# VectorE's product of new-key weight and RWKV value, placed behind the second gate-up product in a fused decoder-layer kernel

## The chip, the cores and the metric

One core of one Trainium2 chip runs the whole kernel. The metric is device time in microseconds (us). Engines are named as in the profile: PE is TensorE's matmul and PEld its weight load, DVE is VectorE, ACT is ScalarE, POOL is GpSimd, SP is SyncE.

## The reference

Input x is 32 items of 256 tokens by 256 channels, with a context of 77 rows for each item. Each item goes through three blocks, each followed by a residual and a layer norm:

```
k, v, r = (x mixed with x shifted by one token) @ Wk, Wv, Wr
for t: p = max(pp, u + k);  y = (e^(pp-p) aa + e^(u+k-p) v) / (e^(pp-p) bb + e^(u+k-p))
       aa, bb, pp = decayed state + the new key's weight times v (or times 1), new maximum
x1 = LN(x + (sigmoid(r) * y) @ Wo)
x2 = LN(x1 + cross-attention(x1, context))     # 16 heads of 16, RMS norm, rotary, softmax
out = LN(x2 + BitLinear(silu(BitLinear(x2, gate)) * BitLinear(x2, up), down))   # inner 1024
```

The product that the change moves is "the new key's weight times v", the input to the recurrence that gives aa.

## The kernel before, in words

All 32 items go through a software pipeline that is written out by hand: each engine has a function `body(s)` that lists its work for one step, and in step i the entry `s[k]` is item i - k. So one step does the newest item's key product and, on DVE, the RWKV values of item i - 2, the maxima of item i - 4 and the gate-up products of item i - 5. A steady step is one item. `schedule` writes out all steps one after the other; there is no loop left in the program, and every engine issues in exactly the order of its list. Steps are counted below as DVE's list counts them: 0 to 36. Engines meet only through semaphores, on which the helper functions wait.

What DVE's list (the last `body`) does around the change:

- `maxima(b, n)`, n from 0 to 7 (L1304): one reduction of 128x308 scores in PSUM to four row maxima. PE makes score n in `score` (L911), alternately in banks pb1 and pb0; score n from 2 on waits for maxima 0 to n - 2 to be done, as the bank must be free.
- `ffn_gate(b, u)`, u from 0 to 3 (L1241): hid = silu(gate) * up, 128x512. It waits for ACT's silu (`gate`, L695) and for PE's `up_product` (L1000, tile pu). PE's next up product waits for it (there is one bank pu), and so does ACT's silu two further on.
- `rwkv_v` (L1167): ev = -e_new * pv, 128x512, with v read from PSUM bank pv. It waits for `e_ready[0]` (ACT's exponential) and `kvr_ready[2]` (PE's value product), both of the step before.
- `rwkv_state_v` (L1192): the scan over ev that gives aa. It waits for `ev_ready`, the one semaphore that `rwkv_v` increments. POOL's `rwkv_num` (L580) waits for aa.
- `q_squares` (L1283), `ffn_hidden_max` (L1247), `rwkv_mix` (L1127), `q_scaled` (L1296), `k_squares` (L1289), the second scan `rwkv_max` (L1136) and `normalise` (L1311, L1313) come later in the same step, in this order; `normalise` waits for the attention output of PE (L956).

What PE's list does in the same stretch: `score` 4 and 5, `up_product` 1, `score` 6, `gate_product` 2, `score` 7, `maxima_transpose` (L918, waits for all eight maxima), `gate_product` 3, `up_product` 2, `shifted_halves` 0 (L931 and L936, waits for ACT's copy m_t of the transposed maxima, L719), `keys_values` (L891), `up_product` 3 (waits for gate-up product 2), `shifted_halves` 1, the next item's key product, and the attention products (L956).

ACT's list there: silu 2, the copy m_t (L719), silu 3, a table load (L625), `power_q` (L650, waits for `q_squares`), the softmax exponentials (L728), and later `power_k` (L650, waits for `k_squares`).

SP and POOL issue nothing in the moved step; `rwkv_v` is one DVE instruction and has no DMA. The bank pv that it reads is next written by `rwkv_out` on PE, which waits for `rw`, a product that depends on aa. The tile e_new is next written by ACT behind a wait for `rw`.

Of the kernel before, what the change touches and what calls it, by code (L numbers as in the profile page):

```python
# [45 lines left out]
def build(nc, x, xt, ctxt, vecs, wts, rope_q, rope_k, qnw, knw, wg, wu, wd, out):  # L46
# [3 lines left out]
    with st:  # L50
# [243 lines left out]
        def wait(eng, s, value):  # L294

            if not (isinstance(value, int) and value <= 0):
                eng.wait_ge(s, value)  # L297
# [787 lines left out]
        def _(dve):  # L1085
# [36 lines left out]
            def rwkv_mix(b, p, n):  # L1122

                dve.wait_ge(dx_ready, b + 1)
                wait(dve, kvr_ready[n], b)
                for g in range(G):
                    last = v.scalar_tensor_tensor(out=mix[:, n, g, :], in0=dx[:, g, :],  # L1127
                                                  scalar=vec[:, (0, 2, 1)[n], g:g + 1],
                                                  in1=x_t[p][:, g, 0:T], op0=ALU.mult, op1=ALU.add)
                last.then_inc(mix_ready, 1)  # L1130
# [32 lines left out]
            def rwkv_v(b):  # L1163

                dve.wait_ge(e_ready[0], b + 1)
                dve.wait_ge(kvr_ready[2], b + 1)
                v.scalar_tensor_tensor(out=ev[:, :, :], in0=e_new[:, :, :], scalar=-1.0,  # L1167
                                       in1=pv[:, :].rearrange("p (g t) -> p g t", g=G), op0=ALU.mult, op1=ALU.mult).then_inc(ev_ready, 1)
# [26 lines left out]
            def rwkv_den2(b):  # L1195

                dve.wait_ge(e_ready[3], b + 1)
                dve.wait_ge(den_ready, b + 1)
                wait(dve, newton_ready, b)
                v.scalar_tensor_tensor(out=den[:, :, :], in0=e_r[:, :, :], scalar=1.0, in1=den_cur[:, :, :],  # L1200
                                       op0=ALU.add, op1=ALU.mult).then_inc(den2_ready, 1)
# [32 lines left out]
            def ffn_gate(b, u):  # L1234

                j, nb = u // 2, u % 2
                dve.wait_ge(sil_ready, 4 * b + u + 1)
                dve.wait_ge(up_ready, 4 * b + u + 1)
                if u == 0:
                    wait(dve, hu_ready, 2 * b)  # L1240
                v.tensor_tensor(out=hid[:, j, nb * 512:(nb + 1) * 512], in0=gate_silu[:, u % 2, :], in1=pu[:, :], op=ALU.mult  # L1241
                                ).then_inc(h_ready, 1)

            def ffn_hidden_max(b, j):

                dve.wait_ge(h_ready, 4 * b + 2 * j + 2)
                v.tensor_reduce(out=hmax[:, j:j + 1], in_=hid[:, j, :], axis=AX, op=ALU.max, apply_absolute_value=True  # L1247
                                ).then_inc(hmax_ready, 1)

            def ffn_scale(b, n):  # L1250

                if n == 0:
                    dve.wait_ge(hmax_ready, 2 * b + 2)
                    for j in range(J):
                        last = v.tensor_scalar(hmax_clip[:, j:j + 1], hmax[:, j:j + 1], up_scale[:, j:j + 1], Q_EPS, ALU.mult, ALU.max)
                    last.then_inc(hscale_ready, 1)
                elif n == 1:
                    dve.wait_ge(hscale_ready, 3 * b + 1)
                    v.tensor_scalar(down_scale[:, :], hmax_clip[:, :], wd127[:, 2:3], None, ALU.mult)
                    v.reciprocal(hmax_rec[:, :], hmax_clip[:, :]).then_inc(hscale_ready, 1)  # L1260
                else:
                    dve.wait_ge(hscale_ready, 3 * b + 2)
                    wait(dve, hu_ready, 2 * b)
                    v.scalar_tensor_tensor(out=hid_scale[:, :], in0=hmax_rec[:, :], scalar=127.0, in1=up_scale,  # L1264
                                           op0=ALU.mult, op1=ALU.mult).then_inc(hscale_ready, 1)
# [14 lines left out]
            def q_squares(b):  # L1280
                dve.wait_ge(qcopy_ready, 2 * b + 1)
                wait(dve, qms_ready, b)
                v.tensor_reduce(out=qss[:, :], in_=qsq[:, :].rearrange("p (h d) -> p h d", d=DH), axis=AX, op=ALU.add  # L1283
                                ).then_inc(qss_ready, 1)

            def k_squares(b):
                dve.wait_ge(kcopy_ready, 3 * b + 1)
                wait(dve, kms_ready, b)
                v.tensor_reduce(out=kss[:, :], in_=ksq[:, :].rearrange("p (h d) -> p h d", d=DH), axis=AX, op=ALU.add  # L1289
                                ).then_inc(kss_ready, 1)  # L1290

            def q_scaled(b):
                dve.wait_ge(qrope_ready, 2 * b + 2)
                dve.wait_ge(qrs_ready, b + 1)
                wait(dve, qt_ready, b)
                v.tensor_tensor(out=qr[:, :, :].rearrange("p j (h d) -> p (j h) d", d=DH),  # L1296
                                in0=qab[:, :].rearrange("p (h d) -> p h d", d=DH),
                                in1=qrs[:, :, None].broadcast_to([P, J * HEADS, DH]), op=ALU.mult).then_inc(qr_ready, 1)

            def maxima(b, n):  # L1300
                j, g, part = n // 4, n // 2 % 2, n % 2
                dve.wait_ge(sc_ready, 8 * b + n + 1)
                c0 = part * HALF + g * HH
                v.tensor_reduce(out=m_pad[:, j, c0:c0 + HH],  # L1304
                                in_=pb[1 - n % 2][:, 0:4 * S].rearrange("p (h s) -> p h s", s=S),
                                axis=AX, op=ALU.max).then_inc(max_ready, 1)
# [15 lines left out]
            def body(s):  # L1322

                if s[4]: maxima(s[4][0], 3)
                if s[5]: ffn_gate(s[5][0], 0)
                if s[4]: maxima(s[4][0], 4)
                if s[4]: maxima(s[4][0], 5)
                if s[2]: rwkv_v(s[2][0])
                if s[4]: maxima(s[4][0], 6)
                if s[4]: maxima(s[4][0], 7)  # L1330
                if s[5]: ffn_gate(s[5][0], 1)
                if s[3]: q_squares(s[3][0])
                if s[5]: ffn_hidden_max(s[5][0], 0)
                if s[5]: ffn_gate(s[5][0], 2)
                if s[1]: rwkv_mix(s[1][0], s[1][1], 0)
                if s[1]: rwkv_mix(s[1][0], s[1][1], 1)
                if s[5]: ffn_gate(s[5][0], 3)
                if s[3]: q_scaled(s[3][0])
                if s[5]: ffn_hidden_max(s[5][0], 1)
                if s[3]: k_squares(s[3][0])  # L1340
                if s[5]: ffn_scale(s[5][0], 0)
                if s[2]: rwkv_den2(s[2][0])
                if s[5]: ffn_scale(s[5][0], 1)
                if s[2]: rwkv_state_v(s[2][0])
                if s[5]: ffn_scale(s[5][0], 2)
                if s[1]: rwkv_max(s[1][0])
                if s[4]: normalise(s[4][0], 0)
                if s[4]: normalise(s[4][0], 1)
                if s[1]: rwkv_z(s[1][0])
                if s[1]: rwkv_exponent(s[1][0], 1)  # L1350
                if s[2]: rwkv_output(s[2][0])
                if s[1]: rwkv_exponent(s[1][0], 0)
                if s[1]: rwkv_mix(s[1][0], s[1][1], 2)
                if s[4]: attention_residual(s[4][0], s[4][1])
                if s[1]: rwkv_exponent(s[1][0], 2)
                if s[4]: ln_stats(1, s[4][0])
                if s[4]: ln_aggregate(1, s[4][0])
                if s[5]: ffn_residual(s[5][0], 0, s[5][1])
                if s[2]: rwkv_residual(*s[2])
                if s[3]: maxima(s[3][0], 0)  # L1360
                if s[2]: ln_stats(0, s[2][0])
                if s[2]: ln_aggregate(0, s[2][0])
                if s[3]: maxima(s[3][0], 1)
                if s[4]: ffn_quantise(s[4][0], s[4][1], 0)
                if s[4]: ffn_quantise(s[4][0], s[4][1], 1)
                if s[4]: ffn_quantise(s[4][0], s[4][1], 2)
                if s[4]: ffn_quantise(s[4][0], s[4][1], 3)
                if s[1]: rwkv_r(s[1][0])
                if s[5]: ffn_residual(s[5][0], 1, s[5][1])
                if s[1]: rwkv_state_1(s[1][0])  # L1370
                if s[5]: ln_stats(2, s[5][0])
                if s[1]: rwkv_current(s[1][0])
                if s[3]: maxima(s[3][0], 2)
                if s[5]: ln_aggregate(2, s[5][0])
# [42 lines left out]
```

## Time and profile before

| | |
|---|---|
| median of 3 runs | 1139.47 us (1138.07, 1139.47, 1139.64) |
| profiled execution, own time | 1138.92 us |
| its span, first to last instruction | 1136.8 us |
| mean granted clock of PE | 0.962 |
| PE busy | 1011.5 us, 89%, 6434 instructions |
| PEld busy | 751.3 us, 66% |
| DVE busy | 955.0 us, 84%, 2310 instructions |
| ACT busy | 890.8 us, 78%, 1654 instructions |
| POOL busy | 637.2 us, 56%, 1148 instructions |
| DMA | 36.90 MB, mean 32 GB/s |

Busy time is the time in which the engine executed an instruction of its own; it includes no waits. PE's ends are modelled and its matmuls overlap, so its busy share is not its share of peak. "Idle before" in square brackets behind an instruction is the engine's idle time just ahead of it, with what ended it. Instructions that follow each other on DVE overlap by some hundredths of a us in these records: one is still writing while the next starts.

### The profile page before, as it was taken

How to read it: one execution, taken by the hardware profiler on the slowest of the kernel's cores; microseconds unless marked ns; L12 is line 12 of the kernel's file. 1: busy time of each engine (PE TensorE's matmuls, PEld its weight loads, DVE VectorE, ACT ScalarE, POOL GpSimd, SP SyncE). 2: the span in 40 equal slices, each digit the busy share in tenths (PEclk: the TensorE clock that was granted, in tenths of full speed). 3: DMA queues.
4: the chain of work that ended last, by engine and by line, in shares of the span. 5: the costliest groups of instructions: out<-in, count | busy, mean ns of one | idle time of the engine just before them, and what ended most of it. 6: DMA issues, size and time to landing. Idle time of an engine off the chain costs nothing. (4 is left out here: it accounts for less than half of the span.)

```text
span 1136.8 us, 21243 instructions
## 1 busy us (share of the span) xinstructions
PE 1011.5 (89%) x6434; PEld 751.3 (66%) x6466; DVE 955.0 (84%) x2310; ACT 890.8 (78%) x1654; POOL 637.2 (56%) x1148
## 2 busy tenths in 40 slices
PE   4549999999999999999999999999999999998774
PEld 3337677677777677677777767677777776676551
DVE  5666899989888999989889999989989999985543
ACT  4355788888888888888888888888888888886755
POOL 6654566565556666565556665555656665554300
PEclk8867999999999999999999999999999999998986
DMA  6000111111100111111101111111101111100000
GB/s 230 20 23 4 25 26 33 34 33 35 34 18 20 35 34 33 34 33 34 35 14 24 35 34 34 33 33 35 34 4 34 35 33 34 34 16 13 13 10 18
DMA packets 83109, 36.90 MB, mean 32 GB/s; under 512 B 54837, under 2 KB 82485, under 8 KB 82997
## 3 DMA queue, kind: packets, MB, share of 16 engines
q1 hardware_dynamic: 82997, 35.56, 11.6%
q8 instruction: 52, 0.85, 0.3%
q14 instruction: 60, 0.49, 0.1%
HBM read 24.62 MB, written 8.39 MB: 29 GB/s over the span
## 5 line engine op out<-in xcount | busy, mean ns | idle before, releaser
L510 POOL TENSOR_TENSOR veps<-mv,ln_eps 128x2 f32<-128x2 f32 x96 | 18.7, 195 | 268.5 <-DVE mv L1119 268.5
L956 PEld LDWEIGHTS pb<-v_blk,p_t 128*128 128x128 f32 (+1 forms) x1280 | 149.4, 193 | 9.7 <-ACT p_t L728 9.7
L956 PE MATMUL pb<-v_blk,p_t 128*128 128x51 f32 (+2 forms) x1280 | 152.7, 276 | 2.1 <-ACT p_t L728 2.1
L695 ACT ACTIVATE gate_silu<-pg,gu_scale 128x512 f32<-128x512 f32 x128 | 87.9, 687 | 56.8 <-PE pg L1000 54.5
L728 ACT ACTIVATE p_t<-pb 128x512 f32<-128x512 f32 x160 | 90.7, 587 | 44.5 <-PE pb L936 26.2
L1304 DVE TENSOR_REDUCE m_pad<-pb 128x4 bf16<-128x308 f32 x256 | 113.8, 466 | 7.8 <-PE pb L911 7.5
L1241 DVE TENSOR_TENSOR hid<-gate_silu,pu 128x512 f32<-128x512 f32 x128 | 87.2, 681 | 24.1 <-PE pu L1000 20.1
L625 ACT ACT_TABLE_LOAD x74 | 94.9, 1283 | 1.3
L1127 DVE SCALAR_TENSOR_TENSOR mix<-dx,vec,x_t 128x256 f32<-128x256 f32 x192 | 89.9, 524 | 6.5 <-POOL dx L567 6.5
L574 POOL TENSOR_TENSOR den_cur<-e_cur,bb 128x512 f32<-128x512 f32 x32 | 37.8, 1180 | 93.5 <-DVE bb L1183 93.5
L861 PE MATMUL pk<-mix,w_sb 128*128 128x256 f32 x256 | 72.2, 409 | 14.5 <-DMA w_sb<-wts 7.7
L1000 PE MATMUL pu<-wu_q,xq_t 128*128 128x512 bf16 x256 | 79.0, 391 | 3.7 <-DVE hid L1241 1.5
L931 PE MATMUL pb<-q_t,k_blk 64*128 64x256 f32 x512 | 80.9, 407 | 1.3 <-ACT p_t L728 0.8
L747 ACT ACTIVATE x<-raw,nmean,rstd 128x256 f32<-128x256 f32 x128 | 69.9, 593 | 14.9 <-POOL nmean L518 13.5
L733 ACT ACTIVATE hid_int<-hid,magic_p,hid_scale 128x1024 f32<-128x1024 f32 x64 | 78.4, 1228 | 1.7 <-DVE hid_scale L1264 1.7
L1247 DVE TENSOR_REDUCE hmax<-hid 128x1 f32<-128x1024 f32 x64 | 77.4, 1209 | 0.1
L1000 PE MATMUL pg<-wg_q,xq_t 128*128 128x512 bf16 x224 | 71.6, 391 | 5.8 <-ACT xq_t L644 1.8
L844 PE MATMUL pv<-w_sb,rw 128*128 128x256 f32 x256 | 70.1, 401 | 6.3 <-DVE rw L1208 6.3
L687 ACT ACTIVATE k_blk<-pr,head_mask 128x154 f32<-128x154 f32 x256 | 75.1, 418 | 0.0
L844 PE MATMUL pb<-w_sb,o_t 128*128 128x256 f32 x256 | 66.0, 402 | 7.7 <-ACT o_t L767 7.7
L1112 DVE BATCH_NORM_STATS2 stats<-raw 128x6 f32<-128x256 f32 x192 | 71.0, 412 | 0.8
L1019 PE MATMUL pg<-wd_q,hq_t 128*128 128x256 bf16 x512 | 67.7, 276 | 3.0 <-DVE raw L1270 3.0
(179 smaller groups left out, 2859.6 us busy)
## 6 DMA issues: line engine op xcount, KB each, us to landing
x_t<-xt SPq DMA_DIRECT2D x32, 256.0 KB, 2.7
x_tok<-x SPq DMA_DIRECT2D x32, 256.0 KB, 3.1
out<-outb SPq DMA_DIRECT2D x32, 256.0 KB, 3.4
ctx_t<-ctxt SPq DMA_DIRECT2D x32, 77.0 KB, 3.2
w_sb<-wts SPq DMA_DIRECT2D x8, 256.0 KB, 5.3
v_blk<-v_sb SPq DMA_DIRECT2D x128, 9.6 KB
hid<-wg SPq DMA_DIRECT2D x1, 1024.0 KB, 7.5
hid_int<-wu SPq DMA_DIRECT2D x1, 1024.0 KB, 9.9
```

The lines of the kernel that those rows point to most:

```text
L625: sc.preload_act_table_set(name)
L695: sc.activation(gate_silu[:, u % 2, :], pg[:, :], ACT.Silu, scale=gate_scale[:, u // 2:u // 2 + 1]).then_inc(sil_ready, 1)
L728: sc.activation(flat(p_t[:, q, :, :]), pb[q % 2][:, :], ACT.Exp).then_inc(pt_ready, 1)
L733: sc.activation(hid_int[:, j, :], hid[:, j, :], ACT.Identity, scale=hid_scale[:, j:j + 1], bias=magic_p[:, 0:1]).then_inc(hu_ready, 1)
L844: last = mm(dst[:, j * C:(j + 1) * C], src[:, g, j * P:(j + 1) * P], w_sb[:, w, g, :], start=g == 0, stop=g == G - 1)
L931: mm(pb[half][:, s * T:(s + 1) * T], k_blk[p][rows, g, n * P:(n + 1) * P], q_t[p][rows, g, :], start=True, stop=False)
L956: last = mm(pb[j][:, c0:c0 + NHEAD[n] * VW], p_t[0:k, q, s, j * P:(j + 1) * P], v_blk[p][0:k, g, n, 0:NHEAD[n] * VW], start=q == 0 and s == 0,
L1000: last = mm(dst[:, :], xq_t[:, g, j * P:(j + 1) * P], w[:, g, nb * 512:(nb + 1) * 512], start=g == 0, stop=g == G - 1)
L1127: last = v.scalar_tensor_tensor(out=mix[:, n, g, :], in0=dx[:, g, :], scalar=vec[:, (0, 2, 1)[n], g:g + 1], in1=x_t[p][:, g, 0:T], op0=ALU ...
L1241: v.tensor_tensor(out=hid[:, j, nb * 512:(nb + 1) * 512], in0=gate_silu[:, u % 2, :], in1=pu[:, :], op=ALU.mult).then_inc(h_ready, 1)
L1247: v.tensor_reduce(out=hmax[:, j:j + 1], in_=hid[:, j, :], axis=AX, op=ALU.max, apply_absolute_value=True).then_inc(hmax_ready, 1)
L1304: v.tensor_reduce(out=m_pad[:, j, c0:c0 + HH], in_=pb[1 - n % 2][:, 0:4 * S].rearrange("p (h s) -> p h s", s=S), axis=AX, op=ALU.max).then ...
```

## The change

One line of DVE's list moves: `rwkv_v` of item i - 2 is issued behind maxima 6 and 7 and gate-up product 1, where it was issued between maxima 5 and 6. Nothing else is changed, neither the instruction nor a wait.

```
                 if s[5]: ffn_gate(s[5][0], 0)
                 if s[4]: maxima(s[4][0], 4)
                 if s[4]: maxima(s[4][0], 5)
-                if s[2]: rwkv_v(s[2][0])
                 if s[4]: maxima(s[4][0], 6)
                 if s[4]: maxima(s[4][0], 7)
                 if s[5]: ffn_gate(s[5][0], 1)
+                if s[2]: rwkv_v(s[2][0])
                 if s[3]: q_squares(s[3][0])
                 if s[5]: ffn_hidden_max(s[5][0], 0)
                 if s[5]: ffn_gate(s[5][0], 2)
```

## Rows read from the trace of the kernel before

**Rows 1.** Busy time by engine, steady stretch and one step (us, instructions; granted clock, DMA)
```profile
140.00:1000.00 860.00, 819.01 (x5387) 615.02 (x5413) 784.69 (x1932) 723.01 (x1369) 518.35 (x917) 1.00 0.12 31
566.41:598.43 32.02, 30.52 (x203) 22.96 (x203) 29.16 (x74) 26.96 (x52) 19.25 (x35) 1.00 0.12 32
```

**Rows 2.** Who waited for whom on PE, 140 to 1000 us: total, times, longest
```profile
PE pb L918 <- DVE m_pad L1304: 22.6, 27, 0.8
PE pb L844 <- ACT o_t L767: 6.3, 26, 0.2
```

**Rows 3.** Timeline of one step around the maxima: start, length, engine, what, idle before
```profile
566.41 0.68 DVE L1241 TENSOR_TENSOR hid<-gate_silu,pu 128x512 f32<-128x512 f32 x1
...
567.01 0.85 DVE L1304 TENSOR_REDUCE m_pad<-pb 128x4 bf16<-128x308 f32 x2
...
567.15 0.60 PE L1000 MATMUL pu<-wu_q,xq_t 128*128 128x512 bf16 x2
...
567.53 0.10 PEld L911 LDWEIGHTS pb<-k_blk,q_t 128*128 128x128 bf16 x1 [0.28 <-DVE m_pad L1304]
567.59 0.30 PE L911 MATMUL pb<-k_blk,q_t 128*128 128x308 bf16 x1
...
567.73 0.59 PE L1000 MATMUL pg<-wg_q,xq_t 128*128 128x512 bf16 x2
567.78 0.68 DVE L1167 SCALAR_TENSOR_TENSOR ev<-e_new,pv 128x512 f32<-128x512 f32 x1
...
568.16 0.30 PE L911 MATMUL pb<-k_blk,q_t 128*128 128x308 bf16 x1
...
568.38 0.85 DVE L1304 TENSOR_REDUCE m_pad<-pb 128x4 bf16<-128x308 f32 x2
...
569.29 0.28 PE L918 MATMUL pb<-identb,m_pad 128*128 128x128 bf16 x2 [0.84 <-DVE m_pad L1304]
```

**Rows 4.** The same place of the timeline in step 34, where DVE has no ev left
```profile
1052.29 1.93 DVE L1304 TENSOR_REDUCE m_pad<-pb 128x4 bf16<-128x308 f32 x4 [2.60 <-PE pb L911]
...
1053.41 0.30 PE L911 MATMUL pb<-k_blk,q_t 128*128 128x308 bf16 x1
...
1054.28 0.28 PE L918 MATMUL pb<-identb,m_pad 128*128 128x128 bf16 x2 [0.58 <-DVE m_pad L1304]
```

**Rows 5.** Timeline by engine, from the second product on: DVE, PEld, ACT, POOL
```profile
569.15 0.68 DVE L1241 TENSOR_TENSOR hid<-gate_silu,pu 128x512 f32<-128x512 f32 x1
...
571.47 0.68 DVE L1241 TENSOR_TENSOR hid<-gate_silu,pu 128x512 f32<-128x512 f32 x1
...
574.20 0.69 DVE L1241 TENSOR_TENSOR hid<-gate_silu,pu 128x512 f32<-128x512 f32 x1 [0.47 <-PE pu L1000]
...
577.02 0.40 DVE L1289 TENSOR_REDUCE kss<-ksq 77x16 f32<-77x256 f32 x1
...
578.39 1.25 DVE L1192 TENSOR_TENSOR_SCAN aa<-e_old,ev 128x256 f32<-128x256 f32 x2
...
581.95 0.26 DVE L1311 RECIPROCAL rden<-pb 128x16 f32<-128x16 f32 x1 [1.08 <-PE pb L956]
...
573.28 0.31 PEld L1000 LDWEIGHTS pu<-wu_q,xq_t 128*128 128x128 bf16 x2
...
572.04 0.32 ACT L650 ACTIVATE qln<-qss,rms_eps 128x32 f32<-128x32 f32 x1
...
578.05 0.30 ACT L650 ACTIVATE kln<-kss,rms_eps 77x16 f32<-77x16 f32 x1
...
580.50 1.17 POOL L580 TENSOR_TENSOR num<-d_cur,aa 128x512 f32<-128x512 f32 x1
```

**Rows 6.** Maxima transposes on PE in steps 4, 6 and 33
```profile
84.71 0.28 PE L918 MATMUL pb<-identb,m_pad 128*128 128x128 bf16 x2 [1.06 <-DVE m_pad L1304]
...
152.91 0.28 PE L918 MATMUL pb<-identb,m_pad 128*128 128x128 bf16 x2 [0.84 <-DVE m_pad L1304]
...
1018.78 0.28 PE L918 MATMUL pb<-identb,m_pad 128*128 128x128 bf16 x2 [0.84 <-DVE m_pad L1304]
```

More of the change, by code:

```diff
@@ L1327, in body @@
                 if s[4]: maxima(s[4][0], 5)
-                if s[2]: rwkv_v(s[2][0])
                 if s[4]: maxima(s[4][0], 6)
@@ L1331, in body @@
                 if s[5]: ffn_gate(s[5][0], 1)
+                if s[2]: rwkv_v(s[2][0])
                 if s[3]: q_squares(s[3][0])
```

## The prediction

> **What bounds the kernel now.** I read four views in this order. First the busy times of the steady stretch and of a single step. A step takes 32.02 us, and the granted clock of PE is 1.00, its upper level of 2.4 GHz, all through 140 to 1000 us. In one step PE is busy for 30.52 us, DVE for 29.16, ACT for 26.96 [rows 1]. So PE has only 1.50 us of holes in a step, DVE 2.86 and ACT 5.06. PE is the engine to fill, and a change is worth what it takes out of PE's holes.
>
> Second, PE's waits over the same stretch. One wait stands out: the transposes of the maxima (L918) wait for DVE's maxima, 22.6 us in 27 steps, 0.84 us each; the next one, for ACT's o_t, is 6.3 us in 26 [rows 2]. That is the biggest of PE's holes and the only one over 0.3 us.
>
> Third, the timeline around that hole [rows 3]. DVE does gate-up product 0 (566.41), maxima 4 and 5 (567.01, two in 0.85), then ev (567.78, 0.68 long), then maxima 6 and 7 (568.38, two in 0.85, so done at 569.23), and PE's transposes start at 569.29, 0.06 later. Maxima 6 and 7 don't wait for anything but ev: score 6 was made from 567.59 to 567.89 and score 7 from 568.16 to 568.46. So DVE is late for score 7, with ev in its way, and PE sits idle behind it. Every step repeats this: the transposes stand at 152.91 in DVE's step 6 and at 1018.78 in step 33 with the same 0.84 us [rows 6], 27 steps at a mean of 32.07 us.
>
> Fourth, the rest of the step, to see who takes up a later ev [rows 5]; this is used below.
>
> **The change part by part.** It removes ev from in front of maxima 6 and 7 and adds the same instruction behind gate-up product 1. No DMA, no SP and no POOL instruction moves, and no wait is new.
>
> *Taken out ahead of the maxima.* Back to back, ev costs DVE 0.60 us (from its start at 567.78 to that of maxima 6 at 568.38). Not all of this is won, as score 7 sets a new floor. Score 6 starts 0.06 us after its weight load, which the fourth maximum releases [rows 3]; then gate product 2 follows on PE and only then score 7. All of this hangs on maxima 4 and 5, which don't move. Maxima 6 can start at about 567.94 and be done at 568.39, and maxima 7 starts when score 7 is there. With 568.46 as its end, 0.04 to see it and 0.47 for the reduction (four of them take 1.93 in [rows 4], 0.48 each), maxima 7 is done at 568.97. The transposes then start 0.06 later, at 569.03 where they started at 569.29. **Gain per step: 0.26 us.**
>
> The trace has this case already. In DVE's step 34 no ev is left. There maxima 4 to 7 run in one group of 1.93 us from 1052.29, score 7 starts 1.12 us after maxima 4 started (1.15 in the steady step), and PE's hole ahead of the transposes is 0.58 us, not 0.84 [rows 4]. The difference is 0.26 as well. From maxima 4 to the transposes it is 1.99 us there and 2.28 here, a difference of 0.29. So I take 0.26 and keep 0.29 as the upper figure. An outer bound is the whole 0.60 of ev, if score 7 were no floor; nothing in the rows speaks for it.
>
> *Is the gain kept by PE?* Behind the transposes PE goes on with gate product 3 and up product 2, which needs gate-up product 1. DVE starts this at 569.15 now, right behind maxima 7, and will start it at about 568.89, so it moves by the same 0.26. ACT's copy of the maxima follows PE. Then PE is continuously busy up to the attention.
>
> *Put back behind gate-up product 1.* Here ev costs its 0.60 again, and DVE has spent about 0.34 on waiting for scores 6 and 7. So q_squares and what follows starts 0.34 us later on the clock, 0.60 later as against a PE that is 0.26 earlier. What takes this up, one reader after another [rows 5]:
> - ACT's power_q needs q_squares. It starts at 572.04 now and at 571.78 then; q_squares, which follows gate-up product 1 by 0.60 now (569.75), is done at about 570.77 (569.75 + 0.34 + some 0.68, as the 128x512 instructions beside it). Spare 1.0 us.
> - PE's up product 3 loads weights at 573.28, then 573.02, and needs gate-up product 2. This starts at 571.47 now, at 571.81 then, and is done at 572.49. Spare 0.5 us. This is the narrowest one.
> - Gate-up product 3 waits 0.47 us for PE now and starts at 574.20. DVE will be ready at 573.73 plus 0.34, at 574.07, and PE's tile 0.26 earlier than now, at 573.94. So DVE no longer waits, but from here it is 0.13 us earlier than now, and only 0.13 behind PE's shift.
> - k_squares, at 577.02 now, will be done at 577.29 (0.13 earlier, 0.40 long), and ACT, at 578.05 now, asks for it at 577.79. The scan over ev, moved from 578.39 to 578.26, is done at 579.51, and POOL asks for aa at 580.24.
> - At normalise DVE waits 1.08 us for PE (581.95). The last 0.13 disappears there, and DVE is in step with PE again.
>
> So the cost of the later place is nothing, covered by the 0.47 and the 1.08 us that DVE waits for PE. If this cover were gone, it would be up to 0.34 us a step. From normalise to the next maxima, DVE, PE and ACT all start from PE's attention output, so all are 0.26 earlier and the step becomes shorter by that: 31.76 us.
>
> *The sum.* ev and maxima meet in DVE's steps 4 to 33, 30 steps. Step 4 lies ahead of the pipeline's filling (its transposes at 84.71, step 6's at 152.91 [rows 6], 68.2 us for two steps instead of 64), where other waits decide, so I count 29 steps. 29 x 0.26 = 7.5 us. Against the profiled execution's own 1138.92 us (span 1136.8 and 2.1 around it) this gives 1131.4; against the median of 1139.47, 0.55 higher, 1131.9. I take **1131.8 us**, 0.67% less.
>
> *A rule weighed against the rows.* By the busy shares, DVE stands at 91% of a step (29.16 of 32.02 us) and PE's weight loads at 72% (22.96) [rows 1]. By the Trainium skill (Perfetto Trace Analysis, Identifying the Most-Contended Engine) matmul busy time flatters TensorE, weight-load time is the better measure of it, and for VectorE occupancy is a fair measure; so DVE would be the most contended engine here, and a change that opens a new hole on DVE should cost that hole. By that rule the sum would be the second rival's. The rows of the waits speak against it, as PE's holes are ended by DVE at one point of the step, while DVE waits for PE at others (0.47 us at gate-up product 3, 1.08 at normalise [rows 5]).
>
> **The rivals.**
>
> *Half of it is given back.* DVE is 0.13 us later than PE's shift from gate-up product 3 on. If a reader that I take to have time in hand hangs on it (k_squares for ACT, the scan for POOL), a step wins 0.13. Then 29 x 0.13 = 3.8 us, 1135.7. Against it speak the spare times above, 0.5 to 0.7 us each. Chance 0.08.
>
> *DVE is the bound, slower.* The mechanism: ev now fills the time in which score 7 is being made. Moved out of it, it leaves a hole of 0.34 us on DVE, from maxima 5 to maxima 7, and if DVE's own chain of instructions sets the step, each step is longer by it: 30 x 0.34 = 10.2, 1149.7 us. It decides when DVE's waits for PE behind the maxima are under 0.34 us together; the trace has 0.47 at gate-up product 3 and 1.08 at normalise. This is the case that the page's rule would give. A softer form of it has up product 3 wait for gate-up product 2, when that comes over 0.5 us later than I work out. Chance 0.05.
>
> *Nothing happens.* Score 7 might end later than the modelled end in the trace says, by up to 0.26 us, so that maxima 7 waits in any order; the time stays at 1139.5, within the 0.2% (2.3 us) that a measurement of this kernel can tell. Against it: the smaller hole of step 34. Chance 0.06.
>
> *All of ev is won.* 30 x 0.60 = 18 us, 1121.5. It needs PE to have made score 7 already when maxima 5 ends at 567.86, but it starts only at 568.16. Chance 0.01.
>
> **How the numbers follow.** The forecast has the remaining 0.80. Its own range: 0.20 to 0.29 us in 28 to 30 steps is 5.6 to 8.7 us, and the runs shown differ by 1.6 us, so 1130 to 1135. To hold 8 in 10 with the mis-sizing of a step it reaches a little to both sides, low end 1129.3 and high end 1135.8, which takes in the half of the gain. Faster by over 0.2%: forecast, half and all, 0.89. Within 0.2%: 0.06. Slower: 0.05.
>
> **What would show it.** In the new profile: L918's wait for DVE falls from 0.84 to about 0.58 us per step; a wait of DVE for PE of 0.05 to 0.3 us appears ahead of maxima 6 or 7; DVE's wait of 0.47 ahead of gate-up product 3 is gone, and that ahead of normalise falls from 1.08 to about 0.95; the distance from one transposes to the next becomes 31.76 us; busy times don't move. I would be wrong if up product 3 got a wait for DVE, if ACT waited for q_squares or k_squares, if L918's hole stayed at 0.84, or if it shrank while another of PE's holes grew by as much.

## The result and the profile after

The changed kernel takes 1126.32 us (median of 4 runs, 1123.48 to 1129.59) against 1139.06 for the kernel before (4 runs, 1138.07 to 1139.64): a ratio of 0.990, 95% interval 0.988 to 0.993. More executions followed with the experiments. There it is 1129.12 (6 runs) against 1137.67 (23 runs, 1134.05 to 1143.98), a ratio of 0.993, interval 0.991 to 0.995. All ten runs of the changed kernel have a median of 1128.6 us. So the change is worth about 0.7 to 0.8% (8.5 to 9 us), and the first comparison showed about 4 us more than that.

The profiled execution of the changed kernel took 1124.46 us, with a span of 1122.3. The busy times of the page:

```profile
PE 1004.4 (89%) x6434; PEld 746.5 (67%) x6466; DVE 956.4 (85%) x2310; ACT 890.6 (79%) x1654; POOL 636.8 (57%) x1148
```

and of the steady stretch, in the columns of [rows 1]:

```profile
140.00:1000.00 860.00, 825.72 (x5437) 621.16 (x5463) 791.71 (x1951) 729.59 (x1379) 520.00 (x922) 1.00 0.12 31
```

Of the same 860 us PE is busy for 825.72 instead of 819.01 [rows 1]; PE's and DVE's instructions over the whole span are as many as before and as long. PE's and DVE's waits over 140 to 1000 us (total, times, longest):

```profile
PE pb L918 <- DVE m_pad L1304: 15.5, 27, 0.6
PE pb L844 <- ACT o_t L767: 6.5, 27, 0.2
PE pb L837 <- DVE o_n L1313: 6.1, 27, 0.2
...
DVE rden L1311 <- PE pb L956: 45.4, 54, 1.1
DVE raw L1319 <- PE pb L844: 6.9, 26, 0.3
```

The wait for the maxima fell from 22.6 to 15.5 us in 27 steps, from 0.84 to 0.57 us each [rows 2]. The two other waits of PE stayed at 0.24 and 0.23 us each. DVE's list has no wait ahead of gate-up product 3 any more; the wait ahead of normalise stayed. The same place of the timeline as in [rows 3]:

```profile
559.22 0.68 DVE L1241 TENSOR_TENSOR hid<-gate_silu,pu 128x512 f32<-128x512 f32 x1
559.82 1.96 DVE L1304 TENSOR_REDUCE m_pad<-pb 128x4 bf16<-128x308 f32 x4
561.70 0.68 DVE L1241 TENSOR_TENSOR hid<-gate_silu,pu 128x512 f32<-128x512 f32 x1
562.29 0.68 DVE L1167 SCALAR_TENSOR_TENSOR ev<-e_new,pv 128x512 f32<-128x512 f32 x1
...
559.96 0.60 PE L1000 MATMUL pu<-wu_q,xq_t 128*128 128x512 bf16 x2
560.40 0.30 PE L911 MATMUL pb<-k_blk,q_t 128*128 128x308 bf16 x1
560.54 0.59 PE L1000 MATMUL pg<-wg_q,xq_t 128*128 128x512 bf16 x2
560.97 0.30 PE L911 MATMUL pb<-k_blk,q_t 128*128 128x308 bf16 x1
561.84 0.29 PE L918 MATMUL pb<-identb,m_pad 128*128 128x128 bf16 x2 [0.57 <-DVE m_pad L1304]
```

Four maxima run in one group of 1.96 us from 559.82, though two back to back take 0.85. The 0.26 us over twice 0.85 are DVE waiting for scores 6 and 7. Score 7 ends at 561.27 (560.97 and 0.30), the fourth maximum at 561.78, and the transposes start 0.06 later. ev stands behind product 1. The transposes from step to step, with those of step 34 last:

```profile
85.28 0.28 PE L918 MATMUL pb<-identb,m_pad 128*128 128x128 bf16 x2 [0.57 <-DVE m_pad L1304]
...
117.12 0.28 PE L918 MATMUL pb<-identb,m_pad 128*128 128x128 bf16 x2 [0.57 <-DVE m_pad L1304]
...
148.88 0.28 PE L918 MATMUL pb<-identb,m_pad 128*128 128x128 bf16 x2 [0.57 <-DVE m_pad L1304]
...
1007.16 0.28 PE L918 MATMUL pb<-identb,m_pad 128*128 128x128 bf16 x2 [0.57 <-DVE m_pad L1304]
...
1040.14 0.29 PE L918 MATMUL pb<-identb,m_pad 128*128 128x128 bf16 x2 [0.57 <-DVE m_pad L1304]
```

From step 5 to step 33 it is 890.04 us for 28 steps. The usual step is 31.76 us; a few are longer by 0.1 to 0.3. The kernel before had such steps too, and one of 32.68 us.

**Where the 14.5 us between the two spans came from.** The transposes of the maxima cut the span into parts (us):

| part | before | after | difference |
|---|---|---|---|
| start to step 4 | 84.71 | 85.28 | +0.57 |
| step 4 to step 5 | 36.17 | 31.84 | -4.33 |
| step 5 to step 33 | 897.90 | 890.04 | -7.86 |
| step 33 to the end | 118.02 | 115.14 | -2.88 |

The third part is the change, 28 x 0.265 = 7.4 us; the other 0.4 are the long step of 32.68 us in the first profile of the kernel before, less a step of 31.96 in this one. Of the second, only 0.31 us is the smaller hole (0.88 to 0.57). The rest, and the fourth part, needed an explanation that the prediction did not have.

### The profile page after: what moved, and what is told of

It reads as the page before. It is cut to its first block and busy times, and to the rows that moved or that the text cites. A ratio compares the mean times of both kernels' runs of the same rounds, so it can differ in the third digit from the quotient of the medians.

```text
span 1122.3 us, 21243 instructions
## 1 busy us (share of the span) xinstructions
PE 1004.4 (89%) x6434; PEld 746.5 (67%) x6466; DVE 956.4 (85%) x2310; ACT 890.6 (79%) x1654; POOL 636.8 (57%) x1148
## 5 line engine op out<-in xcount | busy, mean ns | idle before, releaser
L1304 DVE TENSOR_REDUCE m_pad<-pb 128x4 bf16<-128x308 f32 x256 | 116.5, 467 | 10.8 <-PE pb L911 6.3
L574 POOL TENSOR_TENSOR den_cur<-e_cur,bb 128x512 f32<-128x512 f32 x32 | 37.8, 1180 | 94.8 <-DVE bb L1183 94.7
L1000 PE MATMUL pu<-wu_q,xq_t 128*128 128x512 bf16 x256 | 79.1, 391 | 3.7 <-DVE hid L1241 1.5
L1000 PE MATMUL pg<-wg_q,xq_t 128*128 128x512 bf16 x224 | 71.2, 388 | 5.9 <-ACT xq_t L644 1.8
L844 PE MATMUL pv<-w_sb,rw 128*128 128x256 f32 x256 | 69.3, 398 | 6.2 <-DVE rw L1208 6.2
L844 PE MATMUL pb<-w_sb,o_t 128*128 128x256 f32 x256 | 65.3, 399 | 7.9 <-ACT o_t L767 7.9
```

What stands on the lines that cost most here:

```text
L844: last = mm(dst[:, j * C:(j + 1) * C], src[:, g, j * P:(j + 1) * P], w_sb[:, w, g, :], start=g == 0, stop=g == G - 1)
L1000: last = mm(dst[:, :], xq_t[:, g, j * P:(j + 1) * P], w[:, g, nb * 512:(nb + 1) * 512], start=g == 0, stop=g == G - 1)
L1304: v.tensor_reduce(out=m_pad[:, j, c0:c0 + HH], in_=pb[1 - n % 2][:, 0:4 * S].rearrange("p (h s) -> p h s", s=S), axis=AX, op=ALU.max).then ...
```

## The experiments

Three questions: is score 7 the floor that sets the gain (experiments 1 to 4)? Is the later place free (experiments 1 and 5)? And what are the microseconds in the fill and the drain (experiments 6 to 8)? The last experiment tries to go on from here. "Usual step" is the distance between two transposes of the maxima that nearly all of the 28 steps have; "hole" is PE's wait ahead of them.

| kernel | runs | median us | ratio to before, 95% interval | usual step us | hole us |
|---|---|---|---|---|---|
| before | | | | 32.02 | 0.84 |
| changed | 4 | 1126.32 | 0.990 (0.988 to 0.993) | 31.76 | 0.57 |
| e1_after_again | 6 | 1129.12 | 0.993 (0.991 to 0.995) | 31.75 | 0.57 |
| e2_steps_6_to_32 | 6 | 1127.83 | 0.993 (0.991 to 0.996) | 31.75 | 0.57 |
| e3_steps_4_5_33 | 12 | 1134.28 | 0.997 (0.995 to 0.999) | 32.02 | 0.84 |
| e4_no_ev | 10 | 1125.60 | 0.991 (0.989 to 0.993) | 31.75 | 0.57 |
| e5_between_6_7 | 10 | 1143.50 | 1.005 (1.002 to 1.007) | 32.17 | 0.99 |
| e6_before_product_1 | 4 | 1144.83 | 1.007 (1.005 to 1.010) | 32.35 | 0.57 |
| e7_double_late | 7 | 1130.28 | 0.993 (0.990 to 0.996) | 31.76 | 0.57 |
| e8_double_early | 4 | 1153.01 | 1.015 (1.012 to 1.018) | 32.62 | 1.43 |
| e10_current_late | 4 | 1124.93 | 0.991 (0.988 to 0.993) | 31.67 | 0.57 |
| e11_value_in_hole | 4 | 1123.26 | 0.988 (0.986 to 0.990) | 31.63 | none |
| e12_fill_busy | 7 | 1126.46 | 0.992 (0.990 to 0.995) | 31.76 | 0.57 |
| e13_before_again | 12 | 1136.18 | 1.001 (0.999 to 1.002) | 32.02 | 0.84 |

**1. No ev at all (e4_no_ev).** The list of before with the product left out and the scan fed with e_new, so aa lacks the factor v.

```
-                if s[2]: rwkv_v(s[2][0])
...
-                dve.wait_ge(ev_ready, b + 1)
+                dve.wait_ge(e_ready[0], b + 1)
...
-  ... e_old[:, g, :], ev[:, g, :], 0.0, ALU.mult, ALU.add)
+  ... e_old[:, g, :], e_new[:, g, :], 0.0, ALU.mult, ALU.add)
```

> The list of before without ev: the scan for aa runs over e_new in its place, so the product of the new key's weight and the value is left out of aa. My theory (score 7 is the floor of maxima 7): PE's hole ahead of the transposes is 0.57 us and a steady step 31.76 us, exactly as in the changed kernel, so that the later place costs nothing; time as the changed kernel, 1123 to 1130. Rival 'part given back' (the later ev costs something behind gate-up product 1): a step here is shorter than 31.76, down to 31.6. Rival 'all of ev counts': 31.42 us a step, 10 us less than the changed kernel.

Measured: a hole of 0.57 us and a step of 31.75, the changed kernel's to 0.01 us. So the changed kernel is as fast in its steps as one that does not compute ev. The median, 1125.60 us, is in the expected range too. Of ev's 0.60 us, 0.27 stood in PE's way, and none of the rest costs anything in its new place.

**2. ev doubled at its old place (e8_double_early).** One more product of the same form, to a tile that nobody reads:

```
+                v.scalar_tensor_tensor(out=ev_copy[:, :, :], in0=e_new[:, :, :], scalar=-1.0,
+                                       in1=pv[:, :]..., op0=ALU.mult, op1=ALU.mult)
                 v.scalar_tensor_tensor(out=ev[:, :, :], ...
```

> The kernel before with ev computed twice between maxima 5 and 6 (the first result goes to a tile that nobody reads). My theory: ahead of maxima 6 and 7 every us of DVE counts in full, so the hole ahead of the transposes is 1.44 us and a steady step 32.62 us, 17 to 19 us slower than before. Rival (part of it is taken up by what PE and ACT have in hand): under 32.5 us.

Measured: hole 1.43 us, step 32.62, ratio 1.015. The median lies 16.1 us above the kernel before beside it (1153.01 against 1136.88), just under the 17 to 19 that I expected. With no ev, one and two ahead of maxima 6 the hole is 0.57, 0.84 and 1.43 us: the second counts in full, of the first only 0.27 us counts, as score 7 is not there earlier.

**3. ev between maxima 6 and 7 (e5_between_6_7).**

```
+                if s[2]: rwkv_v(s[2][0])
                 if s[4]: maxima(s[4][0], 7)
```

> ev between maxima 6 and 7. My theory (only what stands ahead of maxima 7 counts, and score 7 is its floor): maxima 6 waits 0.15 us for score 6, then ev, then maxima 7 runs 0.1 to 0.15 us later than in the kernel before. PE's hole ahead of the transposes 0.95 to 1.0 us, a steady step 32.13 to 32.18 us, 3 to 5 us slower than before. Rival (ev fills the wait for score 7 and so costs little here): hole under 0.84 us, a step under 32.02.

PE's waits over 140 to 980 us in this kernel:

```profile
PE pb L918 <- DVE m_pad L1304: 25.7, 26, 1.0
```

25.7 us in 26 steps is 0.99 each, and the step is 32.17 us, 0.15 longer than before, as worked out. Maxima 6 waits for its score, and then ev is still ahead of maxima 7. A place "half way" is worse than both.

**4. ev between maxima 7 and product 1 (e6_before_product_1).**

```
+                if s[2]: rwkv_v(s[2][0])
                 if s[5]: ffn_gate(s[5][0], 1)
```

> ev between maxima 7 and gate-up product 1. The transposes start as early as in the changed kernel (hole 0.57 us), but product 1 comes 0.60 us later, and PE's up product 2 waits for it. My theory: a hole of 0.55 to 0.65 us opens ahead of up product 2 and the whole step gets it: 32.3 to 32.4 us, some 17 to 19 us slower than the changed kernel (about 1147). Rival (only maxima 7 matters, product 1 has time in hand): 31.76 us a step.

```profile
PE pb L918 <- DVE m_pad L1304: 14.9, 26, 0.6
PE pu L1000 <- DVE hid L1241: 12.6, 28, 0.5
```

The hole ahead of the transposes is 0.57 us as in the changed kernel, but now PE's next product into pu (L1000) waits for DVE's gate-up product 1: 12.6 us in 28 times, 0.45 each, where it had 0.6 us in four times. The step is 32.35 us, 0.59 longer than with ev one place further; the hole is counted from a modelled end, which can lie behind the start of the next matmul (by 0.12 us at this place in the changed kernel, whose gate product 3 runs from 561.96 for 0.59 us while up product 2 starts at 562.43), and so understates the delay. So the change gains by passing two things, maxima 7 and product 1. The step was as expected; the median of 1144.8 lies 2 us below the 1147 that I had put on it.

**5. ev doubled at its new place (e7_double_late).** The same extra product as in 2, in the changed kernel.

> The changed kernel with ev computed twice behind gate-up product 1 (the first result goes to a tile that nobody reads). It measures what time DVE has in hand there. My theory: 0.60 us more on DVE; gate-up product 2 comes 0.1 to 0.2 us too late for up product 3, so a step is 31.85 to 31.96 us, 3 to 6 us slower than the changed kernel. Rival 'DVE is the bound': 32.36 us a step, 18 us slower. Rival 'the step has more in hand than I worked out': 31.76.

The added lines shift the line numbers of this kernel by one to three. DVE's waits for PE over 140 to 980 us:

```profile
DVE rden L1314 <- PE pb L957: 37.8, 51, 0.9
```

My number was wrong: the step is 31.76 us, unchanged. DVE has at least 0.60 us in hand behind product 1, and the wait ahead of normalise shrank instead (37.8 us in 51 times, 0.74 each; 45.4 in 54, 0.84 each, in the changed kernel). The rival by which DVE is the bound is refuted by 0.6 us a step, in a kernel whose DVE is busy for 93% of a step:

```profile
434.01:465.77 31.76, 30.51 (x202) 22.95 (x203) 29.49 (x74) 26.96 (x52) 19.46 (x35) 1.00 0.12 31
```

Gate-up product 2 did make up product 3's weight load late, as I expected, but the matmul behind it did not move:

```profile
437.38 0.68 DVE L1244 TENSOR_TENSOR hid<-gate_silu,pu 128x512 f32<-128x512 f32 x1
438.11 0.20 PEld L1001 LDWEIGHTS pu<-wu_q,xq_t 128*128 128x128 bf16 x2 [0.18 <-DVE hid L1244]
438.21 0.59 PE L1001 MATMUL pu<-wu_q,xq_t 128*128 128x512 bf16 x2
```

The load waited 0.18 us. The matmul starts 4.20 us behind this step's transposes at 434.01, and in the changed kernel it is 4.20 as well (566.04 and 561.84). I had counted PE's need from the load; up to this much a late load costs nothing.

The wait ahead of normalise gave only 0.2 of the 0.60 us. Most of the rest is in one DVE instruction further on, `q_scaled`. First in the changed kernel, with the POOL instruction beside it, then in e7:

```profile
567.24 0.72 POOL L541 TENSOR_TENSOR ka<-k_sb,ka_t 77x256 f32<-77x256 f32 x1 [0.26 <-ACT v_sb L681]
567.39 1.12 DVE L1296 TENSOR_TENSOR qr<-qab,qrs 128x512 f32<-128x512 f32 x1
```

```profile
439.41 0.85 POOL L542 TENSOR_TENSOR ka<-k_sb,ka_t 77x256 f32<-77x256 f32 x1 [0.41 <-ACT v_sb L682]
440.20 0.68 DVE L1299 TENSOR_TENSOR qr<-qab,qrs 128x512 f32<-128x512 f32 x1
```

Where it starts behind POOL's ka it takes 1.12 us and ends 0.55 after ka's end (568.51 and 567.96); where it starts only as ka ends it takes 0.68. So a DVE that comes later loses less here. It looks as if q_scaled waited for ka, but no run tests that.

**6. Only steps 6 to 32, and only steps 4, 5 and 33 (e2_steps_6_to_32, e3_steps_4_5_33).**

```
-                if s[2]: rwkv_v(s[2][0])
+                if s[2] and not (4 <= s[2][0] <= 30): rwkv_v(s[2][0])
...
+                if s[2] and (4 <= s[2][0] <= 30): rwkv_v(s[2][0])
```

and for the second kernel `(s[2][0] in (2, 3, 31))` in both places.

> ev behind gate-up product 1 in steps 6 to 32 only, at its old place in steps 4, 5 and 33. 27 steps x 0.26 = 7.1 us are won in the steady part in every theory (steps 6 to 32 at 31.76 us each). Sub-theory 'luck' (what the ends add is not due to ev's place in them): the spread and the median are those of the changed kernel plus about 1.1 us, 1125 to 1130. Sub-theory 'shorter fill' (the later product in steps 4 and 5 lets PE's clock rise earlier): median 1131 to 1132, as the 5 us of the ends are not won.

> The complement: ev behind gate-up product 1 in steps 4, 5 and 33 only. Steady steps 32.02 us each in every theory. By the holes at those three steps it wins 0.49 + 0.31 + 0.26 = 1.1 us: 1138 in sub-theory 'luck'. Sub-theory 'shorter fill': 1133, as it wins the 5 us of the ends too.

In the first kernel the holes are 1.06 and 0.88 us in steps 4 and 5, 0.57 from step 6 to step 32 and 0.84 in step 33, in the second the other way round. The first has a median of 1127.83 us, in the band of sub-theory "luck"; the second 1134.28, nearer to the 1133 of "shorter fill" than to the 1138 of "luck". They win 9.8 and 3.4 us, together more than the changed kernel does (8.5 beside them). So the medians of 6 and 12 runs are too coarse by some us to settle what the ends add. The profiles and the granted clock do better, and they are next.

**7. Both kernels again (e1_after_again, e13_before_again).** No edit.

> The changed kernel once more, for more executions of both kernels. Steady part (transposes of the maxima from step 5 to step 33, 28 steps): 889 to 891 us in every theory. Theory 'ends': the 5 us beyond the steady gain come from the fill and the drain, where the granted clock is at its lower level for a part of the time, in stretches that fall differently in each execution. Then the changed kernel's times spread over some 6 us (1123 to 1130) with the mean granted clock (0.968 at the short end, 0.959 at the long one). Sub-theory 'luck': the kernel before spreads as much (1133 to 1140) and its four times so far were all at the long end. Sub-theory 'shorter fill': the kernel before stays at 1138 to 1140 in all executions.

> The kernel before as a run of its own, for a second profile of its fill and drain. Theory 'luck of the ends': its 28 steps from step 5 to step 33 take 897 to 898 us again, and what lies outside them moves by some us from one execution to the next: the first profile had 36.17 us from step 4's transposes to step 5's and 35.5 from step 33's to step 34's; this one will have another pair, between 32 and 38 each. Its times: median 1137 to 1139, as those beside the other runs. Theory 'the ends are the change's': both distances as in the first profile, within 0.3 us.

| part of the span, us | before, first profile | e13 (before) | changed, first profile | e1 (changed) |
|---|---|---|---|---|
| start to step 4 | 84.71 | 84.93 | 85.28 | 84.61 |
| step 4 to step 5 | 36.17 | 32.52 | 31.84 | 32.22 |
| step 5 to step 33 | 897.90 | 897.21 | 890.04 | 889.73 |
| step 33 to the end | 118.02 | 116.54 | 115.14 | 120.64 |
| span | 1136.8 | 1131.2 | 1122.3 | 1127.2 |

The middle part is the same within 0.7 us in each kernel. The parts outside it move by 3 to 6 us between two executions of one kernel, in both directions, and it is PE's clock. From step 4 to step 5, in the window 85 to 120 us, first the kernel before in its first profile, then the same kernel in e13:

```profile
85.00:120.00 35.00, 32.44 (x161) 23.41 (x162) 23.71 (x55) 20.93 (x44) 16.54 (x30) 0.81 0.08 20
```

```profile
85.00:120.00 35.00, 30.91 (x182) 22.14 (x184) 27.37 (x60) 23.50 (x47) 20.00 (x33) 0.95 0.09 20
```

Granted clock 0.81 and 0.95. With them the eight matmuls of the attention's output projection (L844 into pb), same kernel and same place:

```profile
103.19 3.78 PE L844 MATMUL pb<-w_sb,o_t 128*128 128x256 f32 x8 [0.69 <-ACT o_t L767]
```

```profile
101.88 1.99 PE L844 MATMUL pb<-w_sb,o_t 128*128 128x256 f32 x8 [0.69 <-ACT o_t L767]
```

The granted clock over these two stretches is 0.50 and 1.00:

```profile
103.19:106.97 3.78, 3.78 (x9) 3.06 (x10) 1.58 (x5) 2.87 (x9) 0.00 (x0) 0.50 0.03 3
```

```profile
101.88:103.87 1.99, 1.99 (x9) 1.78 (x10) 1.76 (x5) 1.45 (x5) 0.00 (x0) 1.00 0.05 5
```

3.78 us against 1.99: the two levels, 1.2 and 2.4 GHz, of the clock. The first profile of the kernel before, on which I predicted, had such a low stretch there; e13 did not. The two profiles of this one kernel differ by 3.65 us from step 4 to step 5, and that is most of the 4.33 by which the first profiles of the two kernels differ there.

The drain does the same. From step 33's transposes to step 34's, in the changed kernel's first profile and in e1:

```profile
1007.16:1040.14 32.98, 27.22 (x177) 19.28 (x179) 21.63 (x54) 25.41 (x49) 16.79 (x33) 0.95 0.05 12
```

```profile
1006.56:1044.61 38.05, 32.77 (x177) 24.76 (x178) 21.65 (x54) 25.54 (x49) 16.82 (x33) 0.78 0.05 10
```

The same instructions take 5.07 us longer at a granted clock of 0.78 instead of 0.95, and only PE's busy times grow.

In e13 the median is 1136.18 us, a little under the 1137 to 1139 expected. The six times of e1 run from 1126.02 at a mean granted clock of 0.968 to 1132.99 at 0.959, as the theory "ends" has it.

The 23 runs of the kernel before beside e1 spread over 1134.05 to 1143.98, not 1138 to 1140, so "shorter fill" is out and the first four were close together by chance. "Luck" expected 1133 to 1140; the spread is wider still.

**The times at one clock.** The mean granted clock of nearly every execution is on record, and within a kernel it goes with the time: the kernel before ran from 1144.38 us at 0.955 to 1131.91 at 0.968. A straight line with one slope for all kernels but e12 gives 6.7 us for 0.01 of clock. Set to a clock of 0.963 with it, the means are:

| kernel | runs | mean at 0.963, us | won, us | won by the holes, us |
|---|---|---|---|---|
| before | 70 | 1136.7 | | |
| changed | 10 | 1128.2 | 8.5 | 8.2 |
| e2_steps_6_to_32 | 6 | 1129.0 | 7.7 | 7.1 |
| e3_steps_4_5_33 | 12 | 1135.6 | 1.1 | 1.1 |
| e4_no_ev | 10 | 1128.4 | 8.3 | |
| e7_double_late | 7 | 1128.2 | 8.5 | |

The standard errors are 0.2 us for the kernel before and 0.3 to 0.5 for the others. At one clock e2 and e3 add up to the whole within these errors, each wins about what its shorter holes say, and "shorter fill" has nothing left to explain. The changed kernel's first four runs had 0.968, 0.968, 0.962 and 0.959: the two under 1125 us are the two with the high clock.

**8. PE kept busy in the fill (e12_fill_busy).**

```
+                if s[3] and s[3][0] == 0: keep_busy(16)
                 if s[3]: q_transpose(s[3][0])
...
+                if s[3] and s[3][0] == 0: keep_busy(14)
                 if s[3]: keys_transpose(s[3][0])
```

> The changed kernel with 30 matmuls (identity by neg_ind, into a bank that nothing uses yet) in PE's two long holes of the fill: 16 ahead of the first transposes of q, 14 ahead of the first transposes of the keys. They compute nothing that is read. Theory 'clock in the ends': PE's granted clock is at its upper level from about 65 us on, the work of 70 to 92 us runs at full rate, and step 5's transposes come 2 to 4 us earlier than in the changed kernel (117 us there), with the steady step unchanged at 31.76; the median falls by 2 to 3 us as against the changed kernel. Rival (the fill waits for other engines whatever PE's clock): step 5's transposes at 116 to 118 us, or later as the matmuls stand in the way, and no gain.

The granted clock from 50 to 90 us, in tens, first in this kernel and then in e1_after_again, whose drawn-out parts are the same:

```profile
50.00:60.00 10.00, 5.69 (x26) 3.33 (x26) 4.87 (x5) 0.31 (x2) 9.44 (x11) 0.90 0.09 9
60.00:70.00 10.00, 6.09 (x19) 2.29 (x17) 5.42 (x9) 7.52 (x8) 7.16 (x10) 0.67 0.01 1
70.00:80.00 10.00, 8.96 (x32) 6.78 (x32) 7.41 (x19) 6.37 (x15) 2.73 (x5) 0.74 0.00 1
80.00:90.00 10.00, 7.89 (x35) 4.68 (x34) 6.88 (x12) 5.08 (x10) 6.46 (x9) 0.83 0.21 60
```

```profile
50.00:60.00 10.00, 2.29 (x11) 1.76 (x10) 4.86 (x5) 0.36 (x2) 9.44 (x11) 0.74 0.08 7
60.00:70.00 10.00, 0.94 (x5) 0.34 (x3) 5.42 (x9) 7.47 (x8) 7.12 (x10) 0.50 0.02 3
70.00:80.00 10.00, 9.00 (x32) 6.84 (x32) 7.36 (x19) 6.30 (x15) 2.86 (x5) 0.73 0.00 1
80.00:90.00 10.00, 7.89 (x35) 4.60 (x34) 6.80 (x12) 5.16 (x10) 6.47 (x9) 0.83 0.21 60
```

The clock rose in the holes themselves (0.90 and 0.67 against 0.74 and 0.50), but from 70 us on it is the same as without the matmuls, with a low stretch at 70 to 80 us in both. Step 5's transposes come at 116.75 us, 116.83 in e1, as the rival has it. So the idea to raise the clock for the real work did not work, and this says nothing on what the low clock costs; in its profile the drain, with 37.61 us from step 34 to step 35, was among the longest, and its median of 1126.46 is inside the spread of the changed kernel. So no gain is seen, and what a clock that is high behind the holes would bring stays untested.

**9. Going on (e10_current_late, e11_value_in_hole).** In both, DVE's other product with v leaves the stretch ahead of the maxima; the second also puts one of the value product's four pieces of PE work (the second half of the last sum) into the hole:

```
-                if s[1]: rwkv_current(s[1][0])
...
+                if s[2]: rwkv_current(s[2][0])
                 if s[2]: rwkv_state_v(s[2][0])
```
```
-                if s[1]: rwkv_in(s[1][0], 2, 1)
+                if s[1]: rwkv_in(s[1][0], 2, 1, (0,))
...
                 if s[3]: score(s[3][0], s[3][1], 7)
+                if s[1]: rwkv_in(s[1][0], 2, 1, (1,))
```

> The changed kernel with one of the two further moves of e11_value_in_hole alone: DVE's product of the current weight and the value (rwkv_current) goes to ahead of the scan over ev. It takes 0.60 us of DVE out of the stretch ahead of the maxima, but PE's work there is unchanged. My theory: PE fills that stretch already, so score 7 comes 0.1 us earlier at most (up product 1 no longer waits for gate-up product 0): the hole 0.45 to 0.57 us, a step 31.66 to 31.76 us. Rival (DVE sets the stretch): 31.2 to 31.4 us.

> The changed kernel, with two more moves meant to fill the 0.57 us that PE still waits for maxima 7: the last of the value product's four pieces (some 0.43 us of PE) goes behind score 7, and DVE's product of the current weight and the value (rwkv_current, 0.6 us) goes from the stretch ahead of the maxima to ahead of the scan over ev. My theory (PE and DVE run side by side from the attention's output to the maxima, and both are shorter now): 0.2 to 0.43 us less a step, 31.33 to 31.56 us, 6 to 13 us faster than the changed kernel. Rival (the transposes of x2 wait for DVE's x_int, and PE gives it all back there): 31.7 to 31.76. Rival (the later current product makes DVE late in the second half): over 31.76.

e10 has a step of 31.67 us with the hole still at 0.57: PE sets this stretch, and DVE's 0.60 us less are worth 0.09. In e11 the hole is gone:

```profile
PE pb L844 <- ACT o_t L767: 6.2, 26, 0.2
PE pb L837 <- DVE o_n L1314: 5.9, 26, 0.2
PE pr L837 <- DVE rneg L1161: 4.2, 27, 0.2
PE pt L977 <- DVE x_int L1232: 1.1, 3, 0.5
```

but the step is 31.63 us, only 0.13 shorter than in the changed kernel, under the 0.2 to 0.43 that I expected. The timeline says where it went. x2's transposes on PE (L977) and what they need, in e11:

```profile
575.81 1.99 PE L844 MATMUL pb<-w_sb,o_t 128*128 128x256 f32 x8 [0.24 <-ACT o_t L767]
...
584.69 0.40 PE L977 MATMUL pt<-identh,x_int 128*128 128x128 f16 x4
...
584.01 0.62 DVE L1232 TENSOR_SCALAR x_int<-x,x_scale 128x256 f32<-128x256 f32 x2
```

From the output projection (575.81) to x2's transposes it is 8.88 us; in the changed kernel 9.04 (546.19 to 555.23). So 0.16 of the 0.43 us taken out of PE are kept and 0.27 are lost there, as PE starts 0.06 us after DVE's x_int is done (584.01 and 0.62). The weight loads of these transposes wait for x_int 27 times, 14.7 us in all over 140 to 980 us, where the changed kernel has four such waits with 1.1 us. That is the rival of the expectation, in part. Another 0.15 us per step is a wait for rneg (4.2 us in 27 times), which the changed kernel has in a few steps only. e11 is the fastest of the study, ratio 0.988, and its advantage over the changed kernel is what its steps say, 0.13 x 28 = 3.6 us; the medians (1123.26 against 1128.6 of ten runs) are 5.3 apart, which four runs cannot tell from 3.6.

## Why the prediction was right in its mechanism and wrong in its range

- *What bounds the kernel.* Right: PE, with the hole ahead of L918 as the one that ev's place sets.
- *Gain per step.* Forecast 0.26 us with score 7 as floor; measured 0.26 to 0.27 (hole 0.84 to 0.57, step 32.02 to 31.76), and e4_no_ev shows that this floor is all. The upper figure of 0.29 and the outer bound of 0.60 were not reached. The prediction took the length of a reduction as a quarter of step 34's group of four, which holds DVE's waits for scores 6 and 7; the fourth maximum is 0.48 us long in the new profile too (561.30 to 561.78), so the sum stands.
- *The later place costs nothing.* Right, and more room than I worked out: e7_double_late. The wait ahead of product 3 vanished as forecast; the one ahead of normalise stayed at 1.08 instead of 0.95. I had let DVE start product 3 at the end of the mixes (573.73); in these rows it starts 0.08 before the end of what precedes it. The 0.04 that are left go in `q_scaled`, 1.16 us long before and 1.12 now.
- *The count.* 29 steps of 0.26. In the profile it is the holes of 30: 28 x 0.265 = 7.4 in step 6 to step 33, 0.31 in step 5 and 0.49 in step 4, which I had left out as governed by other waits. Together 8.2 us, against 7.5 forecast, and 8.5 by the times at one clock.
- *The step that failed: the base and the range.* I took the spread of the kernel before from three runs that lay within 1.6 us, and gave the fill and the drain no term at all. There PE's granted clock falls to its lower level in stretches that lie differently in each execution. Over all 73 runs the kernel before spreads over 12 us (1131.91 to 1144.38), and its median is 1137.5, not 1139.5. The 0.2% (2.3 us) that I took as what a measurement can tell is far finer than this spread. My first profile had one such stretch in step 4, with 3.7 us to its cost. The rows showed it: 68.2 us for two steps [rows 6]; I noted the length and put it down to waits. The first four runs of the changed kernel happened to be short ones (two of them under 1125). So 1126.3 lies 5.5 us under the forecast and 3 under the low end: 1.9 of them are the base (1139.5 against 1137.5), 1.3 the gain (9.0 between the medians, where my figure took 7.7 off), and 2.2 the luck of these four runs (1128.6 over ten). Even the median of the ten is 0.7 us under my low end.
- *The rivals.* "DVE is the bound", the case of the Trainium skill's rule (Perfetto Trace Analysis, Identifying the Most-Contended Engine), is refuted: 0.60 us more on DVE a step changed nothing (e7_double_late), though DVE is busy 93% of a step there. (That matmul busy time "flatters" TensorE is the prediction's word; the page of the Trainium skill says that it is not a good measure of how close TensorE is to its roofline.) "Half is given back", "nothing happens" and "all of ev is won" each fail on the step length of 31.76 us.

What stays open: no run here controls where the low stretches of the clock fall, so why an execution gets more or fewer of them is not shown. The e2 and e3 medians, which together win 13 us where the whole wins 8.5 to 9, show how far 6 to 12 runs of this kernel can mislead as long as the clock is left out.

## What to carry to other kernels

On an engine that feeds the bottleneck, look at what stands between two dependent instructions, and move it behind the last one that the bottleneck waits for: behind maxima 7 and also behind product 1, as between them it cost 0.59 us a step. The gain is limited by the next input that comes late, which can be read in the trace (here a drain step without the instruction had it as a natural experiment, 0.58 us). And cut the span at a repeating instruction before explaining a difference: 28 steady steps repeated to 0.7 us, the rest did not. Where the rest moves with the granted clock, compare times at one clock.

## What the runs showed of the hardware

The same kernel on the same inputs took 1131.9 to 1144.4 us in 73 executions on at least two chips, with a mean granted clock of 0.968 in the shortest and 0.955 in the longest. In the two profiled ones the steady stretch has the upper clock throughout, and the fill has 0.81 in one and 0.95 in the other between 85 and 120 us, with matmul groups of 3.78 and 1.99 us. Thirty matmuls, each writing 128x512, in the holes of the fill raised the granted clock there (0.90 and 0.67 against 0.74 and 0.50) and not behind them (0.74 and 0.83 against 0.73 and 0.83). One DVE product of 128x512 took 1.12 us where it started behind POOL's ka and 0.68 where ka was ending.
